# Per-token attention over heads: batch by batch, with a block-diagonal Q as the stationary operand

**Trace summary.** The page is one execution under the profiler, slowest core; times in us unless marked ns, Lnnn a source line. Parts: engine busy times, 40 slices in busy tenths (PEclk is TensorE's granted clock), DMA queues, the critical chain, the costliest instruction groups (busy, mean ns, idle before and its releaser), DMA issues.

```text
span 1568.7 us, 20799 instructions
## 1 busy us (share of the span) xinstructions
PE 1305.1 (83%) x8212; PEld 625.9 (40%) x8212; DVE 1004.4 (64%) x1289; ACT 520.7 (33%) x918; POOL 765.8 (49%) x826
## 2 busy tenths in 40 slices
PE   7899999995587879974877889789999988967558
PEld 3545535431232324421333335335455344435454
DVE  3477743577999996569999975444777344004843
ACT  2056543115444441045444421011664511111111
POOL 5344334202999995019999973142443353001203
PEclk9999999996798989967898999898999999977558
DMA  6560001115000000141000012045200020855001
GB/s 191 160 148 3 2 2 28 59 47 222 8 7 14 7 14 14 34 169 68 7 14 7 1 31 55 0 110 121 51 3 3 2 81 26 125 101 73 4 3 54
DMA packets 75232, 81.10 MB, mean 52 GB/s; under 512 B 12192, under 2 KB 62752, under 8 KB 72960
## 3 DMA queue, kind: packets, MB, share of 16 engines
q1 hardware_dynamic: 73600, 79.38, 20.0%
q0 software_dynamic: 1536, 0.40, 0.1%
HBM read 62.79 MB, written 16.58 MB: 51 GB/s over the span
## 4 chain that ended last, share of the span: by engine, by line
PE 49%; POOL 26%; DVE 13%; issue 6%; DMA 3%; ACT 3%; SPq 0%; DVEq 0%; ACTq 0%; POOLq 0%
POOL arena L1066 11%; POOL Wg L1066 5%; PE PS L319 5%; PE PS L395 5%; PE PS L351 4%; POOL arena L1038 4%; PE PS L382 4%; PE PS L919 4%; PE PS L898 3%; PE PS L751 3%; PE PS L1263 3%; PE PS L629 3%; DMA heads_qkv<-arena 2%; POOL Wg L1038 2%; PE PS L423 2%
## 5 line engine op out<-in xcount | busy, mean ns | idle before, releaser
L497 DVE TENSOR_REDUCE nmf<-PS 128x1 f32<-128x384 f32 (+3 forms) x352 | 203.6, 635 | 42.2 <-PE PS L353 42.1
L469 ACT ACTIVATE arena<-PS 128x1024 f32<-128x1024 f32 (+3 forms) x256 | 172.3, 707 | 146.2 <-PE PS L382 145.8
L949 PE MATMUL PS<-arena,ident 128*128 128x512 f32 x336 | 175.0, 658 | 49.0 <-POOL arena L1038 49.0
L1066 POOL TENSOR_TENSOR arena<-arena 128x1024 f32<-128x1024 f32 x84 | 195.7, 2351 | 2.2 <-DVE arena L1141 1.4
L587 POOL TENSOR_SCALAR_AFFINE_SELECT arena<-arena 128x256 f32<-128x256 f32 x256 | 103.0, 408 | 174.3 <-ACT arena L469 155.6
L1019 ACT ACTIVATE PS<-arena 128x511 f32<-128x511 f32 x256 | 165.7, 679 | 49.9 <-DVE arena L1152 30.0
L949 PE MATMUL PS<-Wg,ident 128*128 128x512 f32 x176 | 100.9, 716 | 75.0 <-DVE Wg L1156 39.9
L351 PE MATMUL PS<-arena 96*128 96x384 bf16 (+3 forms) x512 | 130.8, 305 | 9.9 <-DVE arena L488 5.2
L1152 DVE TENSOR_TENSOR_SCAN PS<-PS,arena 128x1024 f32<-128x1024 f32 x54 | 123.3, 2284 | 10.1 <-POOL arena L1066 9.2
L949 PEld LDWEIGHTS PS<-arena,ident 128*128 128x128 f32 x336 | 68.7, 211 | 148.0 <-issue 78.9
L898 PE MATMUL PS<-XT,arena 128*128 128x512 f32 x256 | 125.7, 607 | 0.0
(11 more groups left out here) (175 smaller groups left out, 2317.9 us busy)
## 6 DMA issues: line engine op xcount, KB each, us to landing
arena<-bc_dram SPq DMA_DIRECT2D x16, 1024.0 KB, 12.1
arena<-in_m_win SPq DMA_DIRECT2D x32, 256.0 KB, 2.7
split_q<-arena SPq DMA_DIRECT2D x48, 128.0 KB
arena<-split_q SPq DMA_DIRECT2D x16, 384.0 KB, 4.8
heads_qkv<-arena SPq DMA_DIRECT2D x24, 256.0 KB, 2.3
arena<-heads_qkv SPq DMA_DIRECT2D x12, 512.0 KB, 9.8
arena<-split_q SPq DMA_DIRECT2D x16, 256.0 KB, 5.6
X<-in_x SPq DMA_DIRECT2D x4, 512.0 KB, 5.7
```

The lines of the kernel that those rows point to most:

```text
L469: nc.scalar.activation(PT[:, v % 2, 2 * pair:2 * pair + 2, 0:w], PS[:, 2 + u % 2 * 2:4 + u % 2 * 2, 0:w], ACT.Exp, scale=SCALE).then_inc(m ...
L497: nc.vector.tensor_reduce(nmf[:, g % 2, qt, h:h + n], PS[:, ABANKS[a % NA], 0:n * (qt + 1) * P].rearrange("p (h n) -> p h n", h=n), AX.X, ...
L949: last = nc.tensor.matmul(PS[:, 4 + k % 2, :], ident[:, :], chunk_buffer(q)[:, e, :], start=False, stop=c == NCH - 1 and e == 1)
L1066: nc.gpsimd.tensor_tensor(chunk_buffer(q), dtu[:, k % 2, :].unsqueeze(1).broadcast_to([P, 2, SEQ]), Bbc[:, 2 * c:2 * c + 2, :], ALU.mult). ...
```

**Old kernel.**

| | us |
|---|---|
| median of 3 runs | 1567.68 |
| lowest, highest | 1561.82, 1570.22 |
| the profiled execution's own time | 1570.47 |
| its span | 1568.7 |

**Reference program.**

```python
q = (hidden_states @ wq.T + bq).reshape(B, S, H, D)      # B, S, H, D = 2, 512, 32, 16
k = (hidden_states @ wk.T + bk).reshape(B, S, H, D)
v = (hidden_states @ wv.T + bv).reshape(B, S, H, D)
scores = jnp.einsum('bshd,bstd->bsht', q, k) / np.sqrt(D).astype(np.float32)
probs = jax.nn.softmax(scores, axis=-1)
context = jnp.einsum('bsht,bstd->bshd', probs, v).reshape(B, S, E)
```

**Modification.** Projections go batch by batch (Q, K, V of batch 0, then of batch 1). Q and K come back as 64 rows: four quarters of a batch's tokens times 16 columns, in two groups of rows for the two halves of a quarter, in runs of 64 tokens. GpSimd reorders K to have the heads of a token side by side. Q is spread to a block-diagonal operand of 64 rows x 128 contiguous columns for each index of a token in its group, by four multiplications with a 0/1 mask (VectorE for batch 0, ScalarE for batch 1). One product then gives the scores of four tokens. The score blocks of batch 1 have the V blocks of the first four among them, and V has one buffer in place of two halves.

```diff
-        QKV = [at(2 * HM * i, 2 * HM).rearrange("p (h t) -> p h t", h=HEADS) for i in range(3)]
+        TQ = HALF // 2
+        Qd = at(0, 2 * HM).rearrange("p (t q h) -> p t q h", t=TQ, q=4)
+        Kc = [at(2 * HM + 2048 * b, 2048).rearrange("p (t h) -> p t h", t=TQ) for b in range(BATCH)]
+        Qst, Kst = [[at(off + 2048 * i, 2048).rearrange("p (h t) -> p h t", h=HEADS) for off in (4 * HM, 7 * HM)]
+                    for i in range(2)]
...
-        HPROJ = [(i, b, mm) for i in range(3) for b in range(BATCH) for mm in range(KC)]
+        HPROJ = [(i, b, mm) for b in range(BATCH) for i in range(3) for mm in range(KC)]
         NP = len(HPROJ)
 
         def heads_order(nxt):
 
-            order = [("proj", i) for i in range(2 * NP // 3 + 3)]
-            rest_ = [("proj", i) for i in range(2 * NP // 3 + 3, NP)]
+            order = [("proj", i) for i in range(NP // 2 + 1)]
             for e in range(NB):
-                order.append(("s", e))
-                if rest_:
-                    order.append(rest_.pop(0))
-            order += [(kind, e) for kind, n0 in (("s", NB), ("pv", 0), ("ct", 0)) for e in range(n0, n0 + NB)]
+                order += [("s", e), ("proj", NP // 2 + 1 + e)]
+            order.append(("qd", 1))
+            order += [("proj", i) for i in range(NP // 2 + 1 + NB, NP)]
+            order += [("s", NB + e) for e in range(4)]
+            for e in range(4, NB):
+                order += [("pv", e - 4), ("s", NB + e)]
+            order += [("pv", e) for e in range(4, NB)] + [("ct", e) for e in range(NB)]
...
+            def copies_back(i, b):
+                for q in range(4):
+                    for g in range(1 if i == 2 else 2):
+                        t0, n = b * SEQ + q * HALF + g * TQ, HALF if i == 2 else TQ
+                        row = 32 * q + HD * (q % 2) if i == 2 else 64 * g + HD * q
+                        dst = (Qst[b], Kst[b], Vst)[i][row:row + HD, :, :]
+                        sp.dma_start(dst, split_h[i, :, t0:t0 + n].rearrange("(h d) t -> d h t", d=HD)
+                                     ).then_inc(m[("q_in", "k_in", "v_in")[i]], DMA)
...
-                for r in (2 * b, 2 * b + 1):
-                    row = 32 * r + (HD * (r % 2) if i == 2 else 0)
-                    sp.dma_start(QKV[i][row:row + HD, :, :],
-                                 split_h[i, :, r * 2 * HALF:(r + 1) * 2 * HALF].rearrange("(h d) t -> d h t", d=HD)
-                                 ).then_inc(m[("q_in", "k_in", "v_in")[i]], DMA)
...
         def heads_pool(pool, own):
...
+            def keys(b):
+                pool.wait_ge(m["k_in"], 8 * DMA * (b + 1))
+                nc.gpsimd.tensor_copy(Kc[b], Kst[b].rearrange("p h t -> p t h")).then_inc(m["kc"], 1)
+
+            keys(0)
             for e in range(2 * NB):
+                if e == NB - 1:
+                    keys(1)
...
         def heads_pe(pe, nxt):
...
-                    if u == 0:
-                        pe.wait_ge(m["q_in"], 4 * DMA)
-                        pe.wait_ge(m["k_in"], 4 * DMA)
-                        pe.wait_ge(xt_ready, NT * ATTN_H + NT)
+                    b, g = u // NB, u % NB // 4
+                    if u % NB == 0:
+                        pe.wait_ge(m["qd"], 4 * (b + 1))
+                        pe.wait_ge(m["kc"], b + 1)
...
-                        for r in range(4):
-                            last = nc.tensor.matmul(PS[32 * r:32 * r + 32, 4 + u % 4, j * HEADS:j * HEADS + HEADS],
-                                                    QKV[0][32 * r:32 * r + HD, :, t], QKV[1][32 * r:32 * r + HD, :, t],
-                                                    start=True, stop=True, tile_position=(32 * r, 32 * r))
+                        last = nc.tensor.matmul(PS[:, 4 + u % 4, j * HEADS:j * HEADS + HEADS],
+                                                Qd[rows, t, :, :].rearrange("p q h -> p (q h)"), Kc[b][rows, t, :],
+                                                start=True, stop=True, tile_position=(64 * g, 0))
...
         def heads_act(act, nxt):
...
+                elif kind == "qd":
+                    act.wait_ge(m["q_in"], 8 * DMA * BATCH)
+                    act.wait_ge(m["s_ps"], NB)
+                    for q in range(4):
+                        nc.scalar.activation(Qd[:, :, q, :], Qst[u].rearrange("p h t -> p t h"), ACT.Identity,
+                                             scale=group4[:, q:q + 1]).then_inc(m["qd"], 1)
...
         def heads_dve(dve, own, nxt):
...
+            dve.wait_ge(m["q_in"], 8 * DMA)
+            for q in range(4):
+                nc.vector.tensor_scalar(Qd[:, :, q, :], Qst[0].rearrange("p h t -> p t h"), group4[:, q:q + 1], None, ALU.mult
+                                        ).then_inc(m["qd"], 1)
...
-                if NB + 2 <= e < NB + 6:
-                    v_transposed(0, e - NB - 2)
-                if e == 2 * NB - 1:
-                    dve.wait_ge(m["s_ps"], 2 * NB)
-                    v_transposed(1, 0)
-            for c in range(1, 4):
-                v_transposed(1, c)
+                if 4 <= e < NB:
+                    if e == 4:
+                        dve.wait_ge(m["v_in"], 4 * DMA)
+                        dve.wait_ge(m["kc"], 1)
+                    v_transposed(0, e - 4)
+                if NB + 3 <= e < NB + 7:
+                    if e == NB + 3:
+                        dve.wait_ge(m["qd"], 8)
+                        dve.wait_ge(m["kc"], 2)
+                        dve.wait_ge(m["v_in"], 8 * DMA)
+                    v_transposed(1, e - NB - 3)
```

More of the change, by code:

```diff
@@ L164, in hybrid_kernel @@
         DMA = 16
-        att_names = ["wo", "fill", "ring", "hi", "mid", "lo", "v_ps", "v_sb", "nm3", "st", "exp", "tri", "pv", "o_sb", "ones", "wk", "wv"]
+        att_names = ["wo", "fill", "ring", "hi", "mid", "lo", "v_ps", "v_sb", "nm3", "st", "exp", "tri", "pv", "o_sb", "ones"]
         SPL = 3
@@ L169, in hybrid_kernel @@
             am[s].update(spl_out=[sem(f"spl_out{s}{i}") for i in range(SPL)],
-                         wq=[sem(f"wq{s}{mm}") for mm in range(KC if s == ATTN_A else 1)], back_k=[sem(f"back_k{s}{b}") for b in range(BATCH)],
+                         w=[sem(f"w{s}{i}") for i in range(6 if s == ATTN_A else 1)], back_k=[sem(f"back_k{s}{b}") for b in range(BATCH)],
                          back_q=[sem(f"back_q{s}{mm}") for mm in range(KC)] + [sem(f"back_q{s}late")],
@@ L298, in attention_sp, with weights_in @@
             later()
+        WK, WQ, WV = 0, 1, 5
+        def weights_in(pe, s, i):
+            if s == ATTN_A:
+                pe.wait_ge(am[s]["w"][i], DMA)
+            else:
+                pe.wait_ge(am[s]["w"][0], 6 * DMA)
         def attention_pe(pe, s, nxt):
@@ L307, in attention_pe @@
                     a = ring_of(step)
[L308 to L313, removed]
+                    weights_in(pe, s, WK if kind == "k" else WQ + mm)
                     pe.wait_ge(xt_ready, NT * s + (NTB if b == 0 and (i < 2 or s == ATTN_A) else NT))
@@ L324, in attention_pe @@
                     n = step[1]
-                    pe.wait_ge(m["wv"], DMA)
+                    weights_in(pe, s, WV)
                     pe.wait_ge(xt_ready, NT * s + NTB * (n + 1))
@@ L1177, in mamba_dve @@
                 ln_apply(dve, nxt, NT - 1)
-        hs_names = ["w", "zero", "prj_ps", "stg", "q_in", "k_in", "v_in", "vt", "s_ps", "sub", "ex", "rs", "p", "pt",
+        hs_names = ["w", "zero", "kc", "qd", "prj_ps", "stg", "q_in", "k_in", "v_in", "vt", "s_ps", "sub", "ex", "rs", "p", "pt",
                     "o_ps", "ct", "ct_ps", "res"]
@@ L1186, in hybrid_kernel @@
         split_h = nc.dram_tensor("heads_qkv", [3, DIM, TOK], F32, kind="Internal").ap()
-        QKV = [at(2 * HM * i, 2 * HM).rearrange("p (h t) -> p h t", h=HEADS) for i in range(3)]
-        token_head = lambda off: at(off, HM).rearrange("p (t g) -> p t g", t=HALF)
[L1190 to L1196, removed]
+        TQ = HALF // 2
[3 more added lines that the diff above has]
+                    for i in range(2)]
+        group8 = at(9 * HM + 2 * HALF + 16, 8).rearrange("p (g q) -> p g q", g=2)
+        group4 = at(9 * HM + 2 * HALF + 24, 4)
+        Vst = at(3 * HM, HM).rearrange("p (h t) -> p h t", h=HEADS)
+        token_head = lambda off: at(off, HM).rearrange("p (t g) -> p t g", t=HALF)
+        VG = [token_head(4 * HM), token_head(7 * HM)]
+        PR = token_head(5 * HM)
+        PRT = [token_head(6 * HM), XT[:, :, :].rearrange("p k n -> p (k n)").rearrange("p (t g) -> p t g", t=HALF)]
+        CT = token_head(8 * HM)
+        hw = [at(7 * HM + 2048 * i, 2048).rearrange("p (k n) -> p k n", k=KC) for i in range(3)]
+        stg = at(7 * HM + 6144, 1024).rearrange("p (r n) -> p r n", r=2)
         hmax = at(9 * HM, HALF)
@@ L1228, in heads_sp @@
                     sp.wait_ge(h_out[par], DMA * (u // 2 + 1))
[L1229 to L1232, removed]
-                for r in (2 * b, 2 * b + 1):
-                    row = 32 * r + (HD * (r % 2) if i == 2 else 0)
```

(68 more changed lines are left out.)

**After the run.** The edit cost 1.8% of the run time.

The changed kernel is slower: 1594.52 us (median of 4 runs, 1590.88 to 1595.95) against 1567.43 us for the kernel before on the same chip, a ratio of 1.0181 with a 95% interval of 1.0162 to 1.0199. That is 27 us more. The profiled execution before is the slowest of its four and the one after the quickest of its four, so the traces show 20 of the 27 us.

What follows compares the result with a forecast made beforehand. It took TensorE to bound the heads attention once scores start near 1369 us: second half from 1430, 60 us of blocks plus 8 us waits to 1498, transposes ending at 1503 against 1523; 20 us off gives 1546 us, range 1530 to 1566.

Steps and rivals of the forecast that it cites:

- 20 us off: Whole kernel: the heads attention's transposes end at 1503 us against 1523, some more off if TensorE keeps a higher clock.
- so I give a block no gain: Score blocks: instructions fall to a quarter but each loads four times the columns, so no time saved per block.
- about 4 us on a block: Score blocks of the changed heads attention: each estimated at about 4 us of TensorE time.
- My sum for the second half: Heads attention from about 1430 us: TensorE the limit, 60 us of score and V blocks, about 8 us waits, to 1498.
- the denser TensorE: Heads attention: TensorE with fewer gaps might keep a higher clock, giving some more than 20 us off; no size given.
- V blocks between the last four score blocks: Second half, after four score blocks: eight V blocks of 3.5 us with four score blocks of about 4 us between them.
- where I had put 8 us: Second half of the heads attention: TensorE's waits beside its 60 us of score and V blocks, about 8 us.
- I put 11 us on it: ScalarE's block-diagonal Q for batch 1: adds about 11 us behind the first eight score blocks.
- the 1369 us I gave: Start of scores: about 1369 us, after 13 projections of 3.44 us, the copy and 4 us of GpSimd's key reordering.
- for which I had given 1430 us: Start of the second half of scores: delayed by the second key copy to about 1430 us.
- The strongest way to slower: Q and K copies: 256-byte runs at half rate cost 40 us in all, stalling projections; ends near 1582 us; slower 0.10.

**Why the prediction was wrong.**

I had forecast 1546 us (1530 to 1566), 20 us off, with 0.76 on faster. It came out 27 us slower, at 1594.52 us.

**The main cause: the 128-column stationary load.** One wide product per four tokens costs more of TensorE than four small ones side by side. A block of 16 wide products takes 3.69 us at full clock and 6.97 us at half clock. In the kernel before a block of 64 small ones took 2.45 us and 4.0 us (the latter 2.52 us of products and some 1.4 us in which TensorE stood idle). With only the wide product cut into four of 32 columns, in four column groups of the array, a block takes 1.22 us and 3.3 us, and the kernel 1553.15 us in place of 1594.52 us. With the same four in one column group a block takes 4.17 us and the kernel 1591.84 us. With half the columns moved through the wide operand a block stays at 3.67 us. So the stationary columns loaded one after another set the price: 3.69 us / 32 records (a float32 product leaves two) is 115 ns for a load of 128 columns, 4.17 / 128 is 33 ns for one of 32, and 1.22 / 128 is 9.5 ns for one of 32 whose neighbours load in other column groups. The block-diagonal operand is three quarters zeros, and its load of 128 columns takes 3.5 times as long as one of 32 without neighbours; its four blocks in one load give up the overlap that four tokens in separate parts of the array had.

The Trainium skill, page "TensorE: Matmul & The Clock Gate", section "LDWEIGHTS (loading the stationary operand)", says that the load time goes by the number of columns, columns / 1.2 in ns, whatever the rows; for 128 columns that is 107 ns as an estimate from the page. The trace's 115 ns a record at full clock agrees within 8%; the 218 ns at half clock (6.97 us / 32) do not. The same page, section "The mechanism", says that loads overlap with products in flight only where the row group differs. Here the row group was the same for all four narrow products and only the column group differed, and they went from 33 ns to 9.5 ns apiece, load and product together. So something overlapped among products on the same rows, and there the measurement decides; whether it was a load with a product in flight or the loads with each other the runs don't separate.

**The step that failed.** I wrote that score instructions fall to a quarter but each loads four times the columns, "so I give a block no gain", and put about 4 us on a block. Instructions and columns do balance on paper. The step missed that the four small loads of the kernel before went into four row groups and four column groups and overlapped, while the wide one has nothing beside it. It also missed the clock: the small products took 2.45 us a block at full clock and 2.52 us at half, the wide ones 3.69 and 6.97 us, and the second half of the kernel before already ran at half clock. At full clock a wide block would have met my 4 us.

My sum for the second half was 68 us (1430 to 1498): 32 us of score blocks, 28 us of V blocks, 8 us of waits. It took 92.3 us (72.2 us before): 55.3 us of score blocks, 20.4 us of V blocks and 16.6 us of waits. With narrow products it took 69.8 us. In the first half the eight score blocks took 33.4 us in place of 26. I had also hoped for more if the denser TensorE kept a higher clock; it was busy without a gap for the first 27.40 us of the second half, at a granted clock of 0.50.

**The order of the V blocks.** I counted on V blocks between the last four score blocks to save time. They cost 11 us: with all V blocks after the scores the kernel took 1583.38 us. TensorE follows one fixed order, and each V block waits for VectorE to reduce, subtract, sum and transpose behind the score block just done, 2.95 us with TensorE idle each time. There are five such waits in the trace of the changed kernel, and the first is longer by the 1.8 us of V's own transpose: 16.6 us, where I had put 8 us. With all V blocks behind the scores none of them is left, and the V blocks follow each other at 3.4 us. That order was not run together with the narrow products.

**Q's spreading by ScalarE.** I put 11 us on it from a 512-column pass; the four passes took 15 us, since they read and write against the layout (3.78 us a pass; in order 1.99 us). Leaving the second spreading out saved only 6 us, at 1588.42 us: the projections still ran until 1443.68 us, so the second half started 1.9 us earlier, and the higher clock of its first four score blocks (0.61 in place of 0.50) gave 4.65 us.

**What was right.** The scores do start earlier, at 1359.87 us, even before the 1369 us I gave. Only the lead was spent by the ninth block, for which I had given 1430 us and which started at 1445.59 us; with narrow products it started at 1426.01 us. My own terms did not fit 1430: from 1369 us, eight score blocks of 4 us and eight projections of 3.44 us reach 1428.5 us, and the 11 us for ScalarE come on top. The strongest way to slower that I named, the 256-byte runs at half the rate with 1582 us, did not happen; that its time was near is chance. Between 1344.9 and 1357 us the DMA engines moved 1.57 MB at a mean of 130 GB/s with 4256 of 4512 packets under 512 bytes; the kernel before moved 1.57 MB in 1 KB and 2 KB packets at a mean of 121 GB/s between 1366 and 1379 us. The Trainium skill, page "DMA: Bandwidth & Descriptors", section "Why small descriptors are slow (HBM only)", gives 256-byte descriptors an overhead of 27%. This case doesn't show it: the copies in short runs went no slower.

**What the clock is and is not.** Half clock nearly doubles a wide block (6.97 us against 3.69), so it makes the loss larger. A different clock isn't the difference between the kernels: the kernel before, the changed one and the one with narrow products all ran their second half at 0.50 to 0.52. Nor does it take the wait for ScalarE to bring it down: with that wait gone and TensorE busy without a gap, the clock fell from 1.00 to a mean of 0.61 over the first four score blocks and to 0.50 after them. The wait makes it fall earlier. In the changed kernel, with projections between the score blocks, it was 0.91 from 1380 to 1420 us. What of the load-bound products lets it fall stays open.

**What to carry to other kernels.**

Where a float32 product moves few columns, cost it by the columns of its stationary operand that are loaded one after another, and read that price from records of the same width; a block-diagonal operand pays for its zeros. Here four products of 32 stationary columns in four column groups beat one of 128, by 41 us, idle time between the products included. Read the price at the clock that the stretch has: the small strided products cost nearly the same at both levels, the wide ones nearly double at half clock. When an engine walks a fixed order, put a dependent block behind enough other work that its producer has finished; directly behind the block that feeds its producer, it turns the whole chain into waits.

**What the runs showed of the hardware that I had not expected.**

- Products with 32 stationary columns, in four column groups with the same rows, took 9.5 ns a record at full clock (1.22 us / 128), their loads included; in one column group, and one set of PSUM rows, 33 ns (4.17 us / 128).
- Stationary columns 256 bytes apart held a 128-column load at 221 ns (7.07 us / 32) at a granted clock of 0.69 as well as at 0.50, where contiguous ones took 115 ns at full clock and 218 ns at half.
- Score products of 16 rows and 32 stationary columns read with a stride, in four row and column groups, took 2.45 us a block at a granted clock of 1.00 and 2.52 us at 0.50. Contiguous columns, with 64 rows and four column groups, took 1.22 us at 1.00 and 1.93 us at 0.50.
- The clock fell from 1.00 to 0.50 while TensorE's matmul and weight-load columns were both full (22.70 and 22.58 of 22.70 us, at a mean of 0.61), in blocks of 128-column loads that move 32 columns each. With 16 moved it was lower in the first half too, 0.81 from 1372 to 1445 us against 0.91, and the kernel took 1601.93 us.
- A pass over 128x2048 float32 that read with the last two axes exchanged and wrote in runs of 32 took 3.78 us on ScalarE and 2.03 us on VectorE; with reads and writes in order it took 1.99 us and 1.28 us.
- In the kernels with 128 score records a block TensorE stands idle once near the start of the second half, which the profile puts down to issue: 6.96 us at 1446.95 us before, 7.82 us at 1436.08 us with narrow products, 2.18 us at 1460.49 us with narrow products in one column group. Each time it ends 2 to 4 us after the layer's copies have left the DMA engines. The kernels with 32 records a block have no such idle time. What fills it was not followed.
